# Attention scores with the low-part products of q on half arrays

## The edit

The first product of each bank, with the high part of q, stays as it was. The second, with the low part of q, runs over 64 rows that hold the high part of the keys: for the first bank of a piece partitions 0 to 63, for the second partitions 64 to 127. To that end the keys' high part lies in partitions 0 to 63 in even chunks of 512 keys and in partitions 64 to 127 in odd ones, and the low part in the others. The two high-part products of a piece now come first, then the two low-part ones. The product of the low part of q with the low part of the keys is no longer computed.

```diff
                     for h in range(H):
                         wait(dve, key_hi, H * u + h + 1)
-                        part = kT[HD:P, h, bass.ds(u * CN, CN)]
-                        dve.scalar_tensor_tensor(out=part, in0=key_bank[h % 2][HD:P, :], scalar=bk[HD:P, h:h + 1],
+                        low = slice(HD, P) if k == 0 else slice(0, HD)
+                        part = kT[low, h, bass.ds(u * CN, CN)]
+                        dve.scalar_tensor_tensor(out=part, in0=key_bank[h % 2][low, :], scalar=bk[low, h:h + 1],
                                                  in1=part.bitcast(F32), op0=ALU.add, op1=ALU.subtract)\
                            .then_inc(key_lo[h % 2], 1)
...
                 for bank in range(PIECE // BANK):
                     at = slice(bank * BANK, (bank + 1) * BANK)
                     col = pp * PIECE + bank * BANK
-                    for part in range(2):
-                        last = pe.matmul(score_bank[:, at], q[:, h % 2, part, t * P:(t + 1) * P],
-                                         kT[:, h, col:col + BANK], start=part == 0, stop=part == 1)
+                    pe.matmul(score_bank[:, at], q[:, h % 2, 0, t * P:(t + 1) * P], kT[:, h, col:col + BANK],
+                              start=True, stop=False)
+                for bank in range(PIECE // BANK):
+                    at = slice(bank * BANK, (bank + 1) * BANK)
+                    col = pp * PIECE + bank * BANK
+                    high = slice(bank * HD, (bank + 1) * HD)
+                    last = pe.matmul(score_bank[:, at], q[high, h % 2, 1, t * P:(t + 1) * P],
+                                     kT[high, h, col:col + BANK], start=False, stop=True)
                 last.then_inc(score_made, 1)
```

## The computation

```python
def _L0_gnn_ref(x, adj_matrix, attn_mask, Wqkv, bqkv, Wout, bout, graph_bias):
    qkv = x @ Wqkv + bqkv
    q, k, v = jnp.split(qkv, 3, axis=-1)
    qh, kh, vh = (split_heads(q), split_heads(k), split_heads(v))
    scores = jnp.einsum('hnd,hmd->hnm', qh, kh) * SCALE
    scores = scores + graph_bias * adj_matrix[None, :, :]
    scores = jnp.where(attn_mask[None, :, :] == 0, jnp.float32(-1000000000.0), scores)
    attn = jax.nn.softmax(scores, axis=-1)
    out = jnp.einsum('hnm,hmd->hnd', attn, vh)
    out = out.transpose(1, 0, 2).reshape(n, d)
    return out @ Wout + bout
x = _layernorm(x + _L0_gnn_ref(x, adj, adj, ...), axis=-1)      # layer 0
```

## Baseline

| | us |
|---|---|
| median of 3 runs | 3362.86 |
| profiled execution: its own time | 3361.22 |
| its span in the profile | 3359.5 |
| TensorE busy | 3191.2 (95%) |
| VectorE busy | 1994.7 (59%) |
| ScalarE busy | 2032.8 (61%) |

### Its profile

One profiled execution on the slowest core, in us unless ns is written; L12 is line 12 of the kernel. 1 busy time (PEld: TensorE's weight loads), 2 busy tenths in 40 slices (PEclk: granted clock), 3 DMA queues, 4 the chain that ended last, 5 costly groups with the idle time before them and its releaser, 6 DMA issues. The chain is left out here.

```text
span 3359.5 us, 50093 instructions
## 1 busy us (share of the span) xinstructions
PE 3191.2 (95%) x17828; PEld 2313.4 (69%) x17828; DVE 1994.7 (59%) x3456; ACT 2032.8 (61%) x3113; POOL 385.2 (11%) x208
## 2 busy tenths in 40 slices
PE   7579999999999999999998799999999999999998
PEld 4257777777777777777775455555578888778886
DVE  3346666656666666666653987777444444555554
ACT  2137777767777777777774767777655555543332
POOL 1100000000000000000001555555200000000000
PEclk9779999999999999999998899999999999999999
DMA  2303333322333322333316233332467877875551
GB/s 80 111 16 95 98 101 100 98 65 84 99 98 101 99 82 68 95 99 101 100 49 239 94 138 138 127 124 98 134 257 271 301 280 271 302 245 205 188 205 69
DMA packets 156702, 463.99 MB, mean 138 GB/s; under 512 B 18064, under 2 KB 53008, under 8 KB 140048
## 3 DMA queue, kind: packets, MB, share of 16 engines
q1 hardware_dynamic: 150160, 439.54, 39.1%
q0 software_dynamic: 6272, 20.98, 2.0%
HBM read 372.38 MB, written 88.08 MB: 137 GB/s over the span
## 5 line engine op out<-in xcount | busy, mean ns | idle before, releaser
L664 DVE CUSTOM_DVE_ANT_0 at_probs<-at_score,at_bias 128x1024 f32<-128x1024 f32 x512 | 626.7, 1224 | 467.8 <-PE at_score L485 462.0
L596 ACT ACTIVATE at_pT<-at_turn 128x1024 f32<-128x1024 f32 x512 | 522.0, 1020 | 299.4 <-PE at_turn L497 299.3
L485 PE MATMUL at_score<-kT,at_q 128*128 128x512 f32 x2048 | 628.0, 429 | 30.8 <-DVE at_maxima L664 22.6
L590 ACT ACTIVATE at_probs<-at_probs,at_minus_max 128x1024 f32<-128x1024 f32 x512 | 584.7, 1142 | 27.6 <-DVE at_minus_max L669 27.6
L510 PE MATMUL at_o<-at_pT,at_values 128*64 128x256 f32 x4096 | 498.3, 385 | 0.0
L497 PE MATMUL at_turn<-at_ident,at_probs 128*128 128x128 f32 x4096 | 490.1, 273 | 0.0
L497 PEld LDWEIGHTS at_turn<-at_ident,at_probs 128*128 128x128 f32 x4096 | 463.4, 140 | 35.7 <-issue 2.1
L1184 PE MATMUL gl_upper<-gl_early,gl_first_wh 128*128 128x512 f32 x1024 | 460.7, 593 | 1.4 <-ACT gl_early L1349 1.4
L485 PEld LDWEIGHTS at_score<-kT,at_q 128*128 128x128 f32 x2048 | 361.1, 192 | 141.9 <-DVE at_maxima L664 72.9
L510 PEld LDWEIGHTS at_o<-at_pT,at_values 128*64 128x64 f32 x4096 | 271.4, 136 | 202.5 <-issue 91.4
L1556 DVE TENSOR_TENSOR gl_lo<-gl_quad,gl_hi 128x512 fp32r<-128x512 f32 x256 | 175.2, 690 | 249.3 <-ACT gl_kept_kept L1375 248.1
(11 more groups left out here) (128 smaller groups left out, 3944.7 us busy)
## 6 DMA issues: line engine op xcount, KB each, us to landing
at_bias<-in_adj SPq DMA_DIRECT2D x128, 512.0 KB, 5.2
at_values<-v_heads SPq DMA_DIRECT2D x256, 256.0 KB, 3.2
gl_first_weights<-in_adj SPq DMA_DIRECT2D x32, 2048.0 KB, 8.2
gl_units<-in_adj SPq DMA_DIRECT2D x32, 2048.0 KB, 9.8
adjT<-gl_kept_kept SPq DMA_DIRECT2D x64, 1024.0 KB, 9.7
gl_units<-adjT SPq DMA_DIRECT2D x64, 1024.0 KB, 5.1
gl_early<-x SPq DMA_DIRECT2D x24, 512.0 KB, 7.5
x<-gl_early POOLq DMA_DIRECT2D x16, 512.0 KB, 4.5
```

The costliest lines, as they stand in the source:

```text
L485: last = pe.matmul(score_bank[:, at], q[:, h % 2, part, t * P:(t + 1) * P], kT[:, h, col:col + BANK], start=part == 0, stop=part == 1)
L590: act.activation(part, part, ACT.Exp, bias=minus_max[:, k, t:t + 1], scale=1.0, accum_out=sums[:, k, t, pp:pp + 1]).then_inc(prob_ready, 1)
L596: act.activation(pT[:, j % PT_SLOTS, :], turn_bank[j % 2][:], ACT.Copy).then_inc(pT_ready, 1)
L664: dve.tensor_tensor_reduce(out=probs[:, k, t, at], in0=score_bank[:], in1=bias[:, t, at], scale=SCALE, scalar=LOWEST, op0=ALU.add, op1=ALU ...
```

## Expected

The prediction took TensorE to set the pace in the attention stage. A net 0.2 us over 512 pieces gave 105 us, VectorE took back about 15: 3363 - 90, about 3272 us, range 3218 to 3350.

## Measured

New time over old: 1.0051, so slower.

With the change the kernel takes 3378.66 us at the median of five runs (3376.46 to 3381.71), beside 3361.7 us for the kernel before (3358.94 to 3363.34, five runs). The ratio is 1.0051, 95% interval 1.0036 to 1.0066: 17.0 us slower. The profiled execution has a span of 3375.5 us against 3359.5 us.

What follows compares the result with a forecast made beforehand.

Steps and rivals of the forecast that it cites:

- Halves in rows run side by side: In the score products, two 64-row low-part products in different array halves were expected to run together, as column halves do.
- The saving, 0.275 us a piece: In each score piece, pairing the low-part products was to save one of four products, 0.275 us of 1.10 us.
- The give-back, 0.07 us a piece for loads and change of shape: In each score piece, less hidden 188 ns weight loads and the whole-to-half array change were estimated to cost 0.07 us.
- VectorE taking back 15 us: In beats where VectorE also makes the bias, its bank read ends last and PE waits: about 15 us lost.
- The strongest way to the other side: Score pieces: row halves do not run together, two shape changes cost about 0.1 us a piece; about 3410 us; slower: 0.11.

## Review

### Why the prediction was wrong

The forecast was 3272 us, a gain of 90 us; measured were 3378.66 us against 3361.7 us, ratio 1.0051 (1.0036 to 1.0066), 17.0 us slower. The main cause is what each change of the array's shape costs TensorE, which sets the pace here, 0.13 to 0.20 us: the weight loads of the new shape start only when the products of the old one are nearly through.

**Halves in rows run side by side: right.** The prediction argued it from the value products, sixteen 64-column records at 117 ns each, which already ran side by side in column halves. It set them beside 1.13 us for four records on the whole array, which is the group's length; from start to start those four take 0.78 us (808.76 to 809.54 in the kernel before), 195 ns each, so the argument holds, by less. With the pair of half-array products issued twice the kernel took 3497.36 us, 0.233 us for a further pair; with both products in the same half of the array 3500.34 us, 0.243 us more a piece. One whole product costs 0.218 us by the times of whole kernels, 0.23 us by the timeline. That agrees with the Trainium skill, "TensorE: Matmul & The Clock Gate", section "Part 3: Packing small matmuls — row/col tiling", by which products in different row groups of the array run at the same time.

**The saving, 0.275 us a piece: too large.** A piece is 128 queries x 1024 keys, four score products, and there are 512. The 0.275 us was a quarter of the 1.10 us between the start of a piece's scores and the start of the value products. With one more whole product for each bank the kernel took 3581.98 us, 223.3 us more than before for 1,024 products, 0.218 us each, and 0.23 us each where the timelines are compared at the same granted clock of 1.00. The 1.10 us held four of these, 0.87 to 0.92 us, and a change of shape to the value products. What a piece saves is two whole products less one pair: 0.436 - 0.233 = 0.203 us by the times, 0.46 - 0.24 = 0.22 us by the timelines, 104 to 113 us in all.

**The give-back, 0.07 us a piece for loads and change of shape: this step failed.** It was a guess, and no row stood behind it, though the trace of the kernel before had the price in sight: its load side sits idle 0.36 to 0.37 us ahead of the value products, where the shape changes, and not at all ahead of the transposes, where it doesn't. The change brings one change of shape inside every piece (512), and one more in the half of the pieces that transposes follow (249); the value products had theirs already. In the same products in another order, 249 changes more took the kernel from 3378.66 to 3426.95 us, 0.196 us each by the excess over the kernel before, and 109 fewer gave 3364.44 us, 0.125 us each. The same four products in the new order but on the whole array cost nothing (ratio 1.0, 0.9991 to 1.001).

**The sum with measured terms.** Saved: 104 to 113 us. Lost, an estimate: 512 x 0.196 + 249 x 0.125 = 100 + 31 = 131 us, 0.26 us a piece. That leaves 18 to 27 us slower, beside 17.0 measured. The 0.196 us comes from pieces in which a change from the transposes to the half arrays was added, and is taken over for the change inside a piece; the changed kernel's timeline agrees, with 0.65 us from the first whole product to the half arrays (804.82 to 805.47), 0.19 to 0.21 us more than two whole products.

The Trainium skill, "TensorEngine Tiling (Array Packing)", section "Tiling Modes", has the rule: a change of the tiling mode, as against a change of tile within it, drains TensorE. The traces here agree as far as they show it: the load side idles 0.17 to 0.39 us at each change of shape and the load starts with its matmul, and within the 64x128 shape a second load into the same half starts before the first one is done.

**VectorE taking back 15 us: did not arise.** The wait of TensorE for VectorE's reading of the score bank was 18.3 us in the attention stage before and 16.8 after; TensorE did not get faster, so nothing new ended on VectorE.

**The strongest way to the other side** was put as halves that do not overlap plus two changes of shape, about 0.1 us a piece, 3410 us. Its first half was false; the changes were real but dearer, about 0.26 us a piece. I had tied the price of the changes to the halves not overlapping, when it stands by itself.

What stays open: what each kind of change costs. Both runs that reorder the products swap kinds as well as their number (with the half arrays first, whole to half inside the piece becomes half to whole, and the change at its edges is another one too), so 0.196 and 0.125 us are the net price of one change more or fewer, and by the timelines the two are 0.2 and 0.14 us. No run separated the idle time before a load from the load's own time that is no longer hidden.

### What to carry to other kernels

Half-array products pay by the run, not by the piece: a pair here saved 0.20 to 0.22 us, and entering and leaving its shape cost about 0.20 us and up to 0.13 us more, so one pair between whole-array neighbours loses. A pair placed where the shape changes anyway does better (3378.66 to 3364.44 us by order alone); several pairs in a row, each replacing two whole products, should pay by the same figures, but no run here tried it. Before costing it, look at the load side's timeline for the idle time where the shape already changes, and count the changes from the order in which the products are issued. And take the price of one product from the difference that one more makes, not from a group's time divided by its number, which holds the edges too, and take it from stretches of the two traces that had the same granted clock.

### What the runs showed of the hardware

- Changes of shape cost 0.13 to 0.20 us each on an otherwise full TensorE at a granted clock of 1.00, and the load side of the trace shows them only as idle time, 0.17 to 0.39 us, mostly put down to "issue".
- Two loads of 64 rows into different halves took 0.18 to 0.19 us together, as long as one (185 ns); into the same half 0.29 us.
- 64 rows in place of 128 do not make a product shorter: in the same half a second one of 512 columns cost 0.243 us, beside 0.218 us for a product on all rows (by the timelines 0.24 beside 0.23 us).
